# Moving the normalisation and the reciprocal of a cross-attention step behind a mask product on VectorE

## The chip, the core and the metric

The kernel runs on one core of one Trainium2 chip. Five engines work side by side, each through its own list of instructions in order, and meet by semaphores only: TensorE (PE; its weight loads are listed as PEld), VectorE (DVE), ScalarE (ACT), GpSimd (POOL) and SyncE (SP), whose queue here issues the DMA transfers. The metric is the device time of one execution in microseconds (us). Before the change the median of three runs is 1001.11 us (1000.71 to 1002.61).

## The reference

A perceiver layer: cross attention of 32 queries against 257 context rows for each of 128 batches, then a self attention over the 32 rows, then a mixture of experts. The change lies in the first part:

```
x = x + _L0_xattn_ref(_layernorm(x, axis=-1), ctx_1024, ctx_1024, fside_SxS2_0)
# with
q = queries.reshape(B, L, H, -1); k = keys.reshape(B, S, H, -1); v = values.reshape(B, S, H, -1)
scores = jnp.einsum('blhe,bshe->bhls', q, k)
A = jax.nn.softmax(scale * scores, axis=-1)
A = A * mask
out = jnp.einsum('bhls,bshd->blhd', A, v)
```

Here B = 128, L = 32, S = 257, H = 16 heads of 8 channels. All is float32.

## The kernel before

The cross attention works through 16 tiles of 8 batches. A tile has two halves (h = 0, 1) of four batches; a batch is one step j, and `at` = j % 4 is its place in the half. All order is written out by hand: each engine has a function `steps(t, fresh, final)` which lists its part of a tile's eight steps; tiles 1 to 14 are one loop body (`Fori`), tiles 0 and 15 stand outside it.

What a step does, with the lines that the profile names:

- TensorE `scores` (L402): four products fill SC, the four PSUM banks with the scores of one batch. There is one SC, so they wait until the four exponentials of the batch before have read it.
- VectorE `maxima` (L605): two reductions over SC, each for two of the four groups of heads.
- ScalarE `exponentials` (L545): four, from SC into E with the row sums in den. Each is followed in the trace by a short read of its accumulator.
- TensorE `turn_probs` (L415): four transposes into ETP for each of two pairs of groups, (j, 0) in the same step, (j, 1) in the next one.
- VectorE `keep_probs` (L614): multiplies ETP by the transposed mask into Et. In step j it does first (j - 1, 1), then (j, 0).
- TensorE `weigh_values` (L434): 16 recorded parts of eight products of Et with the values, two steps behind.
- TensorE `turn_keys` (L383), ScalarE `keep_keys` (L526): the keys of a later batch.

Once per half, spread over its steps:

- at = 0: VectorE `norm_stats`, `norm_mean`, `norm_var` (L579, L585, L592) for the queries of the half after, then GpSimd's power (L307) gives xrs. TensorE `turn_last` (L422) and VectorE `keep_last` (L622) treat context row 257 of the half before.
- at = 1: VectorE `invert` (L625, the reciprocal of the softmax sums of the half before) and `normalise` (L599, xn of the half after). TensorE has `weigh_last` (L446, 32 recorded parts) between `weigh_values` and the transposes, and `turn_queries` (L389), which transposes xn, at the end of its step.
- at = 2: ScalarE `keep_sums` (L551), `keep_keys`, and `keep_queries` (L533, Qt), then GpSimd `place_queries` (L332, Qbd), which the scores of the half after need; TensorE `turn_out` (L456), VectorE `own_outputs` (L634, which uses the reciprocal).

The waits that concern the moved instructions: `normalise` waits for xrs and for the transpose of the xn before; it raises `xn_sb`, for which TensorE's `turn_queries` and SP's reload of xh wait. `invert` raises `rden_set`, for which `own_outputs` and, at the start of a later half, ScalarE's `exponentials` wait.

Of the kernel before, what the change touches and what calls it, by code (L numbers as in the profile page):

```python
# [34 lines left out]
def perceiver_layer(nc, x, ctx, fmask, Wq, bq, Wk, bk, Wv, bv, Wo, bo, gate_w, w1, b1, w2, b2, ln_g, ln_b, out):  # L35
    with ExitStack() as es:
# [66 lines left out]
        with ExitStack() as s1:  # L103
# [85 lines left out]
            def batch_before(t, j, n=1):  # L189

                return (t, j - n) if j >= n else (t - 1, j + TB - n)

            def half_after(t, h):

                return (t, 1) if h == 0 else (t + 1, 0)

            def half_before(t, h):

                return (t, 0) if h == 1 else (t - 1, 1)
# [376 lines left out]
            def _(dve):  # L576
                def norm_stats(t, h):
                    dve.wait_ge(x_in[h], 16 * (t + 1))
                    dve.bn_stats(xstat[:, :], xh[:, h, :]).then_inc(xstat_sb, 1)  # L579

                def norm_mean(t, h):
                    m = 2 * t + h
                    dve.wait_ge(xstat_sb, m + 1)
                    dve.nop(nofuse=True)
                    dve.bn_aggr(xmv[:, :], xstat[:, :]).then_inc(xmean_sb, 1)  # L585

                def norm_var(t, h, first=False):
                    m = 2 * t + h
                    dve.wait_ge(xmean_sb, m + 1)
                    if not first:  # L590
                        dve.wait_ge(xrs_sb, m)
                    dve.tensor_scalar(xvar[:, :], xmv[:, 1:2], EPS_LN, None, ALU.add).then_inc(xvar_sb, 1)  # L592

                def normalise(t, h, first=False):
                    m = 2 * t + h
                    dve.wait_ge(xrs_sb, m + 1)
                    if not first:
                        dve.wait_ge(qt_ps, m)
                    dve.tensor_scalar(xn[:, :], xh[:, h, :], xmv[:, 0:1], xrs[:, 0:1], ALU.subtract, ALU.mult).then_inc(xn_sb, 1)  # L599

                def maxima(t, j):
                    b = TB * t + j
                    dve.wait_ge(sc_ps, b + 1)
                    for s in range(2):
                        dve.tensor_reduce(neg_max[:, j % 2, 2 * s:2 * s + 2], SC[:, 2 * s:2 * s + 2, 0:S], AX.X, ALU.max,  # L605
                                          negate=True).then_inc(max_sb, 1)

                def keep_probs(t, j, s, first=False):

                    n = 2 * (TB * t + j) + s  # L610
                    dve.wait_ge(et_ps, n + 1)
                    if not first:
                        dve.wait_ge(av_ps, TB * t + j - 1)
                    dve.tensor_tensor(Et[:, 2 * (j % 2) + s, :, :, :].rearrange("p u k c -> p (u k c)"), ETP[s][:, :],  # L614
                                      mask_T[:, :, :, :].rearrange("p u k c -> p (u k c)"), ALU.mult).then_inc(et_sb, 1)

                def keep_last(t, h):
                    m = 2 * t + h
                    dve.wait_ge(lastt_ps, m + 1)
                    if not (isinstance(t, int) and m == 0):  # L620
                        dve.wait_ge(av_full, m)
                    dve.tensor_tensor(last_Et[0:HB * NQ, :], LAST, mask_last[:, :], ALU.mult).then_inc(lastt_sb, 1)  # L622

                def invert(t, h):
                    dve.reciprocal(rden[:, :], den[:, h, :]).then_inc(rden_set, 1)  # L625

                def own_outputs(t, h):

                    m = 2 * t + h
                    dve.wait_ge(o_ps, m + 1)  # L630
                    dve.wait_ge(rden_set, m + 1)
                    if h == 0 and not (isinstance(t, int) and t == 0):
                        dve.wait_ge(o_t, t)
                    dve.tensor_tensor(O_n[:, :, HB * NQ * h:HB * NQ * (h + 1)].rearrange("p d u -> p u d"),  # L634
                                      OT.rearrange("p (u d) -> p u d", d=DK),
                                      rden[:, :].unsqueeze(2).to_broadcast([P, HB * NQ, DK]), ALU.mult).then_inc(o_n, 1)

                def turn_tile(t):

                    dve.wait_ge(o_n, 2 * t + 2)  # L640
                    if not (isinstance(t, int) and t == 0):
                        dve.wait_ge(x1, t)
                    dve.transpose(O_t[:, :, :].rearrange("p d l -> p (d l)"), O_n[:, :, :].rearrange("p d u -> p (d u)")).then_inc(o_t, 1)

                def steps(t, fresh, final):
                    for j in range(TB):
                        h, at = j // HB, j % HB
                        more = not (final and h == 1)
                        behind = not (fresh and h == 0)
                        if at == 0 and more:  # L650
                            norm_stats(*half_after(t, h))
                        maxima(t, j)
                        if at == 1 and behind:
                            invert(*half_before(t, h))
                        if at == 1 and more:
                            normalise(*half_after(t, h))
                        if at == 0 and more:
                            norm_mean(*half_after(t, h))
                        if not (fresh and j == 0):
                            keep_probs(*batch_before(t, j), 1, first=fresh and j <= 2)  # L660
                        if at == 0 and more:
                            norm_var(*half_after(t, h))
                        if at == 0 and behind:
                            keep_last(*half_before(t, h))
                        if at == 2 and behind:
                            own_outputs(*half_before(t, h))
                        if at == 3 and behind and h == 0:
                            turn_tile(t - 1)
                        keep_probs(t, j, 0, first=fresh and j <= 1)
# [44 lines left out]
                dve.wait_ge(dve_set, 9)  # L714
                dve.wait_ge(cleared, 2)
                run_tiles(steps, dve)
                keep_probs(T - 1, TB - 1, 1)
                keep_last(T - 1, 1)
# [953 lines left out]
```

## Time and profile before

| | before |
|---|---|
| median of 3 runs | 1001.11 us |
| profiled execution, its own time | 1002.61 us |
| its span | 1000.9 us |
| TensorE busy | 829.2 us (83%) |
| VectorE busy | 817.7 us (82%) |
| ScalarE busy | 661.4 us (66%) |
| GpSimd busy | 448.3 us (45%) |
| mean granted TensorE clock | 0.968 of full speed |

The span runs from the first to the last recorded instruction of the profiled execution. A row of the timeline has the start, the time in us (of all that are merged into it), the engine, the line and what is written and read; in brackets the idle time ahead of it and the instruction that ended it. The ends of matmuls are modelled, so their starts are the better evidence. Where a VectorE instruction follows another without waiting, its start can lie before the end of the one ahead.

### The profile page before, as it was taken

Reading aid. Unit: us, or ns where it says so; the run is one execution under the profiler, and the core shown is the slowest. Engines: PE = TensorE matmul, PEld = TensorE weight load, DVE = VectorE, ACT = ScalarE, POOL = GpSimd, SP = SyncE. Lnnn points to the kernel's source line nnn. Section 1 sums busy time; section 2 is a strip of 40 time slices with the busy share of each in tenths; the row PEclk is TensorE's granted clock in tenths of the full one; section 3 lists DMA queues with packets and bytes.
Section 4 is the critical chain, followed back from the end, with each engine's and each line's share of the span. In section 5 each row is a group of like instructions: output and inputs, shape, how many; then the busy total and the mean of one; then the engine's idle time right before and its main releaser. Section 6 shows DMA issues by size and latency. Waiting matters only on the chain. (4 is left out here: it accounts for less than half of the span.)

```text
span 1000.9 us, 29733 instructions
## 1 busy us (share of the span) xinstructions
PE 829.2 (83%) x9453; PEld 669.2 (67%) x9453; DVE 817.7 (82%) x2087; ACT 661.4 (66%) x2102; POOL 448.3 (45%) x437
## 2 busy tenths in 40 slices
PE   4888888888888888888588888887988988988892
PEld 2555555655565565555488888886888877877782
DVE  4788888888888888887588888774899999999994
ACT  3676666666766666666376666663677777677674
POOL 3222222222221222221354444443488778787885
PEclk9999999999999999999798999898999999999997
DMA  3221111111111111114000000000000000000000
GB/s 89 70 68 48 37 48 35 48 37 45 47 39 48 37 48 35 48 34 139 1 2 0 0 0 0 0 0 1 1 7 5 10 5 10 5 5 10 5 6 17
DMA packets 32695, 27.26 MB, mean 27 GB/s; under 512 B 3548, under 2 KB 32408, under 8 KB 32664
## 3 DMA queue, kind: packets, MB, share of 16 engines
q1 hardware_dynamic: 32664, 26.87, 9.2%
q8 instruction: 17, 0.28, 0.1%
q14 instruction: 14, 0.11, 0.0%
HBM read 24.76 MB, written 2.10 MB: 27 GB/s over the span
## 5 line engine op out<-in xcount | busy, mean ns | idle before, releaser
L545 ACT ACTIVATE E<-SC,neg_max 128x257 f32<-128x257 f32 x512 | 235.9, 474 | 135.1 <-DVE neg_max L605 135.1
L415 PE MATMUL ETP<-ident,E 128*128 128x128 f32 x1024 | 166.0, 288 | 65.4 <-ACT E L545 54.1
L614 DVE TENSOR_TENSOR Et<-ETP,mask_T 128x512 f32<-128x512 f32 x256 | 172.7, 685 | 54.3 <-PE ETP L415 49.9
L605 DVE TENSOR_REDUCE neg_max<-SC 128x2 f32<-128x514 f32 x256 | 165.4, 688 | 29.5 <-PE SC L402 26.0
L415 PEld LDWEIGHTS ETP<-ident,E 128*128 128x128 f32 x1024 | 108.3, 142 | 120.3 <-issue 87.9
L1337 PE MATMUL PO<-W,hid 128*128 128x128 f32 x1024 | 137.9, 278 | 18.8 <-ACT hid L1378 18.7
L1402 ACT ACTIVATE Y<-Z,zb,zs 128x128 f32<-128x128 f32 x256 | 111.0, 485 | 60.1 <-DVE zb L1557 60.1
L1337 PEld LDWEIGHTS PO<-W,hid 128*128 128x128 f32 x1024 | 131.2, 192 | 29.0 <-issue 21.6
L1326 PE MATMUL PH<-xT,W 128*128 128x256 f32 x512 | 136.1, 389 | 0.5 <-ACT xT L1370 0.5
L1378 ACT ACTIVATE hid<-PH,b1c 128x256 f32<-128x256 f32 x256 | 105.5, 463 | 20.0 <-PE PH L1326 18.5
L332 POOL TENSOR_TENSOR Qbd<-Qt,hh_scaled 128x512 f32<-128x512 f32 x32 | 40.8, 1276 | 142.6 <-ACT Qt L533 142.6
L545 ACT ACTIVATION_READ_ACCUMULATOR E<-SC,neg_max 128x1 f32 x512 | 103.8, 203 | 0.0
L402 PE MATMUL SC<-Kt,Qbd 32*128 32x257 f32 x1024 | 93.2, 433 | 2.5 <-DVE out_bias L708 0.6
L1326 PEld LDWEIGHTS PH<-xT,W 128*128 128x128 f32 x512 | 88.3, 193 | 10.0 <-ACT xT L1370 0.9
L434 PE MATMUL AV<-Et,V 128*32 128x128 f32 x2048 | 83.5, 279 | 0.1
L1228 POOL TENSOR_TENSOR XB<-xn,b2r 128x512 f32<-128x512 f32 x64 | 81.4, 1275 | 0.8 <-DVE xn L1453 0.8
L1234 POOL TENSOR_TENSOR zr<-zv,neg_half 128x8 f32<-128x8 f32 x32 | 60.0, 1875 | 39.6 <-DVE zv L1543 39.6
L1567 DVE TENSOR_TENSOR U<-Y,gr 128x512 f32<-128x512 f32 x64 | 71.2, 1112 | 5.4 <-POOL acc L1240 2.9
L307 POOL TENSOR_TENSOR xrs<-xvar,neg_half 128x1 f32<-128x1 f32 x32 | 17.6, 550 | 127.3 <-DVE xvar L592 127.3
L434 PEld LDWEIGHTS AV<-Et,V 128*32 128x32 f32 x2048 | 49.9, 109 | 32.6 <-DVE Et L614 31.9
L1086 PE MATMUL PY<-Wo,Oc 128*128 128x128 f32 x256 | 40.0, 320 | 29.5 <-DVE Oc L853 29.5
L402 PEld LDWEIGHTS SC<-Kt,Qbd 32*128 32x128 f32 x1024 | 41.1, 185 | 28.2 <-ACT E L545 22.6
(163 smaller groups left out, 1563.9 us busy)
## 6 DMA issues: line engine op xcount, KB each, us to landing
V<-in_ctx_dram SPq DMA_DIRECT2D x64, 256.0 KB, 2.7
xh<-in_x_dram SPq DMA_DIRECT2D x32, 64.0 KB, 2.2
last_rep<-in_ctx_dram SPq DMA_DIRECT2D x128, 2.0 KB
X<-in_x_dram SPq DMA_DIRECT2D x32, 64.0 KB
out_dram<-Xo SPq DMA_DIRECT2D x64, 32.0 KB, 1.5
W<-in_L_ffn_w_dram SPq DMA_DIRECT2D x1, 1024.0 KB
W<-in_L_ffn_w_dram SPq DMA_DIRECT2D x2, 512.0 KB
b2r<-in_L_ffn_b_dram SPq DMA_DIRECT2D x1, 512.0 KB
```

Of the source, the lines that this page charges most:

```text
L402: i = pe.matmul(SC[:, g, 0:S], Qbd[r, j // HB, j % HB, :, :].rearrange("p q l -> p (q l)"), Kt[r, j, :], start=True, stop=True)
L415: i = pe.transpose(ETP[s][:, c:c + P], E[:, j // HB, NQ * (j % HB) + 2 * s + u, k * P:(k + 1) * P], ident[:, :])
L434: i = pe.matmul(AV[32 * g:32 * g + 32, j % HB, :], V[:, j, k, 32 * g:32 * g + 32], Et[:, 2 * (j % 2) + g // 2, g % 2, k, :], start=(j % HB ...
L545: i = act.activation(E[:, h, at, :], SC[:, u, 0:S], ACT.Exp, bias=neg_max[:, j % 2, u:u + 1], accum_out=den[:, h, at:at + 1])
L605: dve.tensor_reduce(neg_max[:, j % 2, 2 * s:2 * s + 2], SC[:, 2 * s:2 * s + 2, 0:S], AX.X, ALU.max, negate=True).then_inc(max_sb, 1)
L614: dve.tensor_tensor(Et[:, 2 * (j % 2) + s, :, :, :].rearrange("p u k c -> p (u k c)"), ETP[s][:, :], mask_T[:, :, :, :].rearrange("p u k c ...
L1228: pool.tensor_tensor(XB[:, 2 * p:2 * p + 2, :, :], xn[:, :, :].unsqueeze(1).to_broadcast([P, 2, 2, D]), b2r[:, 2 * p:2 * p + 2, :].unsquee ...
L1326: i = pe.matmul(PH[x % 2][:, a, :], W1[:, x, a * P:(a + 1) * P], xT[:, :], start=True, stop=True)
L1337: i = pe.matmul(PO[p % 2][:, 2 * (x % 2) + e, :], hid[:, x % 2, a, e * P:(e + 1) * P], W2[:, x, a, :], start=(a == 0), stop=(a == FH - 1))
L1378: i = act.activation(hid[:, x % 2, a, :], PH[x % 2][:, a, :], ACT.Gelu, bias=b1c[:, FH * x + a:FH * x + a + 1])
L1402: i = act.activation(Y[:, p % 2, k, :], Z[:, p, k, :], ACT.Identity, scale=zs[:, p // 2, f:f + 1], bias=zb[:, p // 2, f:f + 1])
L1567: dve.tensor_tensor(U[:, k, :, :].rearrange("p (x e) d -> p x e d", x=2), Y[:, k, :, :].rearrange("p (x e) d -> p x e d", x=2), gr[:, 2 * ...
```

## The change

In VectorE's `steps` the two calls of the second step of a half move from ahead of the first `keep_probs` to behind it. Instructions, waits and buffers stay the same; TensorE, ScalarE, GpSimd and SP keep their lists.

```
                         maxima(t, j)
-                        if at == 1 and behind:
-                            invert(*half_before(t, h))
-                        if at == 1 and more:
-                            normalise(*half_after(t, h))
                         if at == 0 and more:
                             norm_mean(*half_after(t, h))
                         if not (fresh and j == 0):
...
                             norm_var(*half_after(t, h))
                         if at == 0 and behind:
                             keep_last(*half_before(t, h))
+                        if at == 1 and behind:
+                            invert(*half_before(t, h))
+                        if at == 1 and more:
+                            normalise(*half_after(t, h))
                         if at == 2 and behind:
                             own_outputs(*half_before(t, h))
```

VectorE in the loop body, second step of a half, as a difference (Et is the masked transpose, xn the normalised queries, rden the reciprocal; REGISTER_ALU and ISA rows are bookkeeping of the loop):

```order
 L605 TENSOR_REDUCE neg_max<-SC 128x2 [waits sc_ps]
 L605 TENSOR_REDUCE neg_max<-SC 128x2
+L611 REGISTER_ALU
+L614 TENSOR_TENSOR Et<-ETP,mask_T 128x512 [waits av_ps,et_ps]
 L625 RECIPROCAL rden<-den 128x16
 L599 TENSOR_SCALAR xn<-xh,xmv,xrs 128x128 [waits qt_ps,xrs_sb]
-L611 REGISTER_ALU
-L614 TENSOR_TENSOR Et<-ETP,mask_T 128x512 [waits av_ps,et_ps]
 L611 ISA
 L614 TENSOR_TENSOR Et<-ETP,mask_T 128x512 [waits av_ps,et_ps]
```

One product with the mask, that of the batch before, now stands ahead of the pair; the one of the batch itself stays behind it. The same piece occurs in every half; in the first half of tile 0 there is no reciprocal, and in the last half of tile 15 no xn.

TensorE in the same step, the end of its list (the same before and after), up to the scores of the next step:

```order
L415 MATMUL ETP<-ident,E 128x128 [waits et_sb,exp_sb]
L415 MATMUL ETP<-ident,E 128x128 x3
L383 MATMUL MISC<-ident,V 128x128 [waits kt_sb,ctx_in3]
L383 MATMUL MISC<-ident,V 128x128
L389 MATMUL MISC<-ident,xn 128x128 [waits xn_sb]
L402 MATMUL SC<-Kt,Qbd 128x257 [waits exp_sb,kt_sb]
L402 MATMUL SC<-Kt,Qbd 128x257 x3
```

Nothing moves here; the transpose that reads xn stands directly ahead of the scores.

## Rows read from the trace of the kernel before

**Rows 1.** Busy time by stretch: start:end, us, engines, granted clock, DMA share, GB/s.
```profile
100.00:200.00 100.00, 85.19 (x1417) 58.26 (x1415) 82.51 (x166) 69.44 (x271) 25.10 (x32) 1.00 0.14 42
```

**Rows 2.** Waits from 30 to 480 us: total, times, longest.
```profile
ACT E L545 <- DVE neg_max L605: 125.9, 125, 1.6
...
PEld SC L402 <- ACT E L545: 22.6, 112, 0.3
```

**Rows 3.** Timeline of one step with at = 0: start, us, instruction.
```profile
204.32 0.72 PE L402 MATMUL SC<-Kt,Qbd 32*128 32x257 f32 x8
...
205.84 0.48 ACT L545 ACTIVATE E<-SC,neg_max 128x257 f32<-128x257 f32 x1 [1.06 <-DVE neg_max L605]
...
207.20 0.48 ACT L545 ACTIVATE E<-SC,neg_max 128x257 f32<-128x257 f32 x1
...
207.82 0.72 PE L402 MATMUL SC<-Kt,Qbd 32*128 32x257 f32 x8
```

**Rows 4.** Timeline of VectorE in the step with at = 1 and after it.
```profile
208.61 1.29 DVE L605 TENSOR_REDUCE neg_max<-SC 128x2 f32<-128x514 f32 x2 [0.24 <-PE SC L402]
...
209.82 0.24 DVE L625 RECIPROCAL rden<-den 128x16 f32<-128x16 f32 x1
...
209.98 0.25 DVE L599 TENSOR_SCALAR xn<-xh,xmv,xrs 128x128 f32<-128x128 f32 x1
...
210.61 1.29 DVE L614 TENSOR_TENSOR Et<-ETP,mask_T 128x512 f32<-128x512 f32 x2 [0.38 <-PE ETP L415]
...
212.18 1.29 DVE L605 TENSOR_REDUCE neg_max<-SC 128x2 f32<-128x514 f32 x2 [0.28 <-PE SC L402]
```

**Rows 5.** Timeline of TensorE in the same step.
```profile
209.92 1.22 PE L415 MATMUL ETP<-ident,E 128*128 128x128 f32 x8
...
211.09 0.14 PEld L389 LDWEIGHTS MISC<-ident,xn 128*128 128x128 f32 x1
...
211.19 0.27 PE L389 MATMUL MISC<-ident,xn 128*128 128x128 f32 x1
...
211.40 0.72 PE L402 MATMUL SC<-Kt,Qbd 32*128 32x257 f32 x8
```

**Rows 6.** Timeline, from xn to its transpose in the two later stages.
```profile
481.90 0.60 DVE L815 TENSOR_SCALAR xn<-X,mv,rs 128x128 f32<-128x128 f32 x2 [0.82 <-POOL rs L919]
...
482.56 0.29 PEld L1029 LDWEIGHTS PA<-ident,xn 128*128 128x128 f32 x2 [4.84 <-DVE xn L815]
...
691.08 0.60 DVE L1453 TENSOR_SCALAR xn<-X,mv,rs 128x128 f32<-128x128 f32 x2 [0.82 <-POOL rs L1221]
...
691.80 0.29 PEld L1294 LDWEIGHTS PA<-ident,xn 128*128 128x128 f32 x2 [3.57 <-issue]
```

**Rows 7.** Timeline, the transpose of xn and the scores in tile 15, outside the loop.
```profile
452.02 0.27 PE L389 MATMUL MISC<-ident,xn 128*128 128x128 f32 x1
...
452.31 0.71 PE L402 MATMUL SC<-Kt,Qbd 32*128 32x257 f32 x8
```

**Rows 8.** Timeline of ScalarE in the step with at = 2.
```profile
211.89 0.31 ACT L533 ACTIVATE Qt<-MISC 128x128 f32<-128x128 f32 x1
...
212.91 0.48 ACT L545 ACTIVATE E<-SC,neg_max 128x257 f32<-128x257 f32 x1 [0.71 <-DVE neg_max L605]
```

**Rows 9.** Timeline of the first half, with the clock still at its lower level.
```profile
24.21 0.34 DVE L599 TENSOR_SCALAR xn<-xh,xmv,xrs 128x128 f32<-128x128 f32 x1
...
25.93 0.23 PEld L389 LDWEIGHTS MISC<-ident,xn 128*128 128x128 f32 x1
...
26.49 1.24 PE L402 MATMUL SC<-Kt,Qbd 32*128 32x257 f32 x8
...
30.60 0.72 PE L402 MATMUL SC<-Kt,Qbd 32*128 32x257 f32 x8
```

**Rows 10.** Timeline of TensorE, a wait for exponentials and what is queued behind.
```profile
203.49 0.65 PE L415 MATMUL ETP<-ident,E 128*128 128x128 f32 x4 [0.78 <-ACT E L545]
...
203.97 0.38 PE L383 MATMUL MISC<-ident,V 128*128 128x128 f32 x2
```

More of the change, by code:

```diff
@@ L652, in steps @@
                         maxima(t, j)
[L653 to L656, printed above, removed]
                         if at == 0 and more:
@@ L664, in steps @@
                             keep_last(*half_before(t, h))
+                        if at == 1 and behind:
+                            invert(*half_before(t, h))
+                        if at == 1 and more:
+                            normalise(*half_after(t, h))
                         if at == 2 and behind:
```

## The prediction

> **What bounds the kernel now.** I read four views: the stages' busy table, the waits of the first stage, the timeline of two steps, and each engine's rows around the moved instructions. The change lies in the first stage, the 128 steps that end at about 475 us. There no engine is full: of 100 us TensorE is busy 85, VectorE 83, ScalarE 69, at a granted clock of 1.00 (the higher of its two levels, 2.4 GHz) [rows 1]. So the stage is bound by a chain through several engines. The waits name it: ScalarE waits 125.9 us for the maxima, at all but every step, and the weight load of the scores 22.6 us for exponentials, 112 times [rows 2].
>
> One step of the chain [rows 3]: the scores start on TensorE at 204.32, the first exponential, which ends a wait of 1.06 us for VectorE's maxima, at 205.84, the fourth at 207.20, and it ends at 207.68; the next scores start at 207.82, since SC has one set of banks and all four exponentials must have read it. That is 3.50 us, and none of it is slack: 1.52 through the scores and the first maximum to the first exponential, 1.84 for four, 0.14 back. Whatever starts the scores later makes the stage longer by as much; whatever moves another instruction inside its cover does nothing.
>
> **What the two moved instructions do now.** In the step with at = 1 (second of a half) `invert` (0.24 us) and `normalise` (0.25 us) follow the maxima, which end at 208.61 + 1.29 = 209.90. They run from 209.82 to 209.98 + 0.25 = 210.23. Then VectorE stands idle 0.38 us until 210.61, for transposes [rows 4]: TensorE has the small products of `weigh_last` to do in this step and reaches the transposes for both `keep_probs` only at 209.92 [rows 5]. So both instructions lie wholly inside a wait for TensorE. xn is complete at 210.23, and TensorE asks for it at 211.09 (weight load of `turn_queries`): 0.86 us of slack. The next scores, behind it in TensorE's queue, start at 211.40.
>
> **The change part by part.** Both instructions now stand behind the first of the two `keep_probs`.
>
> (a) The first `keep_probs` gains nothing. It starts at 210.61 because its transposes come then; with 0.33 us less ahead of it, VectorE only waits 0.33 us longer. Worth 0.
>
> (b) `normalise` finishes later. The first `keep_probs` begins at 210.61; with the 0.69 us that an undisturbed one takes it ends at 211.30. The pair behind it today took from 209.90 (end of the maxima) to 210.23, 0.33 us; the reciprocal starts about 0.08 before its predecessor ends. So xn is complete at 211.30 + 0.33 = 211.63, 1.40 us later than now and 0.54 us after the time at which TensorE asks for it.
>
> The Trainium skill ("VectorE: DVE Perf Modes", section "The DRAIN you can't avoid") says that the next vector operation does not start until the pipeline is empty, and then that one which is not held starts earlier. The rows show the overlap of 0.08 us; by the strict form at both borders xn would come about 0.16 us later and the sum below would be 5 us larger. The row is taken.
>
> (c) TensorE waits for it. From the end of xn to the weight load that uses it, two rows are at hand: 481.90 + 0.60 = 482.50 to 482.56, and 691.08 + 0.60 = 691.68 to 691.80 [rows 6]. So 0.06 to 0.12 us. The weight load falls at 211.69 to 211.75, and the transpose (now 0.10 behind its load, 211.09 to 211.19) between 211.69, if it starts with its load, and 211.88, if somewhat behind it.
>
> (d) The scores are queued behind the transpose. Its start is 0.20 us ahead of theirs in the loop (211.19 to 211.40, rounded down) and 0.29 in a tile outside the loop (452.02 to 452.31) [rows 5, 7]. The 0.14 us from the last exponential to the scores is shorter than what this step shows (its exponentials follow the maxima by the same distances, which puts their end at 207.68 + 3.50 = 211.18, and the scores come 0.22 later), so the transpose already sets this start by a little. The scores then start between 211.69 + 0.20 = 211.89 and 211.88 + 0.29 = 212.17, in place of 211.40: a delay of 0.49 to 0.77 us. I take 0.64, a load at 211.73, its transpose at 211.83, and 0.21 behind that the scores at 212.04.
>
> (e) Nothing behind it takes that back. In the next step ScalarE copies the sums, the keys (behind the transpose) and Qt up to 211.89 + 0.31 = 212.20, and then waits 0.71 us for the maxima [rows 8]; keys and Qt move by about the same 0.64 and stay ahead of the exponential, which moves too. Qbd, which GpSimd makes from Qt, is wanted two steps later. The second `keep_probs` follows xn at about 211.55 and ends near 212.24; the maxima of the next step start at 212.18 now [rows 4] and would have to be at 212.82 by the scores alone, so VectorE adds nothing. The reciprocal is used in the next step on VectorE and a half later on ScalarE. SP waits on xn to reload xh and by its queue is past that wait only after the weighing that comes two steps later. GpSimd waits for neither instruction.
>
> (f) How often. Two halves in 16 tiles, less the last: `normalise` runs 31 times in the steps. In the first (t = 0, h = 0) there is no `weigh_last` and TensorE is late: xn runs from 24.21 to 24.55 and its weight load comes only at 25.93 [rows 9]. Behind one product of 0.69 us xn would be complete near 25.3, still ahead of it. Thirty are exposed. In the last half only the reciprocal moves: the 0.16 us between its start and the next instruction's today is covered by the 0.28 us for which VectorE then waits for scores.
>
> **Sum.** 30 x 0.64 = 19.2 us; by the bounds 30 x 0.49 = 14.7 to 30 x 0.77 = 23.1. The profiled execution took 1002.61 us (span 1000.9 and 1.7 around it), so it would be 1021.8. It was the slowest of the three shown, 1.50 above the median of 1001.11; on the median the change gives 1020.3 us, which I predict.
>
> **Rivals.**
> *TensorE is not held.* If the scores could go past the waiting transpose, or the transpose could be served late, only VectorE's own order would count: its second `keep_probs` ends at 212.24 and can let the maxima start at about 212.16 to 212.24, against 212.18. That costs 0 to 0.06 us each, at most 1.8 us: 1001.1 to 1002.9. Against it: at 203.49 TensorE has been idle 0.78 us for an exponential, and the transposes of values behind it (L383), for which all was ready, start only at 203.97, after it [rows 10]. The queue is kept in order. The Trainium skill ("TensorE: Matmul & The Clock Gate", the table of specifications) says that this queue can pull weight loads ahead of matmuls in flight; if the scores' load passed the waiting transpose it would save one load's lead, about 0.1 us of each delay or 3 us in all, while the scores themselves still wait. 6%.
>
> *Faster.* The first `keep_probs` might gain what the pair gives up, and with it VectorE the end of its step. This decides only if its transposes are ready before 210.23; they let the product start at 210.61 [rows 4]. Should they be early, and xn too, the scores could start 0.14 after the exponentials in place of 0.22: 30 x 0.08 = 2.4 us, 998.7. Against it is the idle 0.38 in each loop half that I looked at. 3%.
>
> *Much slower.* A gap of about 0.5 us on TensorE is new. If the granted clock fell to its lower level (1.2 GHz), a step would be that of 26.49 to 30.60, 4.11 us, in place of 3.50 [rows 3, 9]: 120 steps x 0.61 = 73 us, 1094. The idle of 0.78 us for exponentials occurs in a step at clock 1.00 all along, so I give 2%.
>
> *The same mechanism with another size.* Two instructions with waits between which VectorE's queue may stall, or a slower wake-up of TensorE: up to 0.9 us each, 27 us, 1028. Part of the likeliest case's tail.
>
> **How the numbers follow.** The likeliest case, TensorE held by xn, has 89%; the three rivals 6, 3 and 2. Its bounds give 1015.8 to 1024.2; I widen to 1014 to 1027, since the modelled ends of matmuls leave 0.1 us open in each of 30. A measurement of this kernel tells about 0.2% (2 us) from none. Slower by more than that: 89 + 2 = 91%; the same: the 6 of the first rival, 6%; faster 3%.
>
> **What would show it.** In the changed kernel's waits: TensorE's weight load L389 waits for VectorE's xn L599, about 0.5 to 0.6 us each, some 16 us in 30, where no such wait stands now. The idle ahead of the first `keep_probs` in that step grows from 0.38 to about 0.7 us. VectorE's wait for the scores in the step behind grows from 0.28 to about 0.6. The stage's last scores start about 19 us later, the stages behind it keep their length. Wrong: if L389 shows no wait (a), (b) is mis-sized; if it waits and the scores of that step are still 3.58 us after the ones before, then (d) fails; if the other three steps of a half grow shorter than 3.50, (e) does.

## The result, and the profile after the change

The changed kernel takes 1017.89 us (median of 4 runs, 1016.33 to 1019.23), the kernel before 1001.77 us in the runs beside it: a ratio of 1.0161, 95% interval 1.0141 to 1.018, or about 16.1 us slower. The profiled execution took 1017.28 us (span 1015.6, mean granted clock 0.972), 14.7 us more than that of before.

The waits of the cross-attention stage, from 30 to 495 us (who waits, for whom: us in total, times, longest):

```profile
ACT E L545 <- DVE neg_max L605: 129.8, 125, 1.6
...
DVE neg_max L605 <- PE SC L402: 29.6, 90, 0.5
...
PEld SC L402 <- ACT E L545: 17.9, 84, 0.4
PEld MISC L389 <- DVE xn L599: 17.3, 30, 0.7
```

Against [rows 2] one line is new: the weight load of the transpose of the queries, L389, waits for xn, 30 times, 17.3 us in all. And the scores' own weight load waits for exponentials 84 times in place of 112: in the 28 loop halves that are missing, what it waits behind is no longer ScalarE.

VectorE and TensorE in a step with at = 1 of the changed kernel, the counterparts of [rows 4] and [rows 5] (start, us, instruction, in brackets the idle time ahead and what ended it):

```profile
199.95 0.71 PE L402 MATMUL SC<-Kt,Qbd 32*128 32x257 f32 x8
...
202.04 1.22 PE L415 MATMUL ETP<-ident,E 128*128 128x128 f32 x8
...
202.73 0.69 DVE L614 TENSOR_TENSOR Et<-ETP,mask_T 128x512 f32<-128x512 f32 x1 [0.71 <-PE ETP L415]
...
203.34 0.24 DVE L625 RECIPROCAL rden<-den 128x16 f32<-128x16 f32 x1
203.50 0.25 DVE L599 TENSOR_SCALAR xn<-xh,xmv,xrs 128x128 f32<-128x128 f32 x1
203.67 0.68 DVE L614 TENSOR_TENSOR Et<-ETP,mask_T 128x512 f32<-128x512 f32 x1
203.81 0.14 PEld L389 LDWEIGHTS MISC<-ident,xn 128*128 128x128 f32 x1 [0.57 <-DVE xn L599]
203.81 0.33 PE L389 MATMUL MISC<-ident,xn 128*128 128x128 f32 x1 [0.33 <-DVE xn L599]
...
204.07 0.31 PEld L402 LDWEIGHTS SC<-Kt,Qbd 32*128 32x128 f32 x8
204.07 0.72 PE L402 MATMUL SC<-Kt,Qbd 32*128 32x257 f32 x8
...
204.86 1.29 DVE L605 TENSOR_REDUCE neg_max<-SC 128x2 f32<-128x514 f32 x2 [0.50 <-PE SC L402]
...
205.59 0.48 ACT L545 ACTIVATE E<-SC,neg_max 128x257 f32<-128x257 f32 x1 [0.85 <-DVE neg_max L605]
```

Read it with the start of the transposes for the mask products, L415, as zero: 209.92 before and 202.04 here. Both times the first product starts 0.69 us later: the pair that no longer stands ahead of it bought nothing, and VectorE's idle time ahead of the product grew from 0.38 to 0.71 us. xn ends at 203.75, which is +1.71; before it was +0.31. TensorE wanted it at about +1.17. The transpose of xn starts at +1.77, and the scores at +2.03 in place of +1.48. From scores to scores this step is 4.12 us against 3.58, so 0.54 us per half, and 30 x 0.54 = 16.2 us.

The step shown stands for all. Over tiles 1 to 15 the timeline has 119 distances from scores to scores. The median of the 30 from at = 1 to at = 2 went from 3.57 to 4.12 us; the other 89 add up to 314.6 us before and to 314.7 after. From the first scores of tile 1 to the last of tile 15 it is 421.8 us before and 437.9 after.

The following stage begins 16.7 us later. Here is xn of the self attention (source line 815: shortest, median and longest duration in ns, first and last start), first for the kernel before, then for the changed one:

```profile
L815 DVE TENSOR_SCALAR xn<-X,mv,rs x32: 248/333/1115, 481.9 to 658.7; 128x128 f32 x24, 128x128 f32<-128x128 f32 x8
```

```profile
L815 DVE TENSOR_SCALAR xn<-X,mv,rs x32: 248/333/1115, 498.6 to 674.3; 128x128 f32 x24, 128x128 f32<-128x128 f32 x8
```

The span grew by 14.7 us only. The 2.0 us between are in the two later stages, whose code and order are the same; the last section says what they go with.

### The profile page after: what moved, and what is told of

Same layout as the page of the kernel before. It is cut to its first block and busy times, and to the rows that moved or that the text cites. A ratio compares the mean times of both kernels' runs of the same rounds, so it can differ in the third digit from the quotient of the medians.

```text
span 1015.6 us, 29733 instructions
## 1 busy us (share of the span) xinstructions
PE 833.8 (82%) x9453; PEld 668.7 (66%) x9453; DVE 818.2 (81%) x2087; ACT 664.7 (65%) x2102; POOL 448.4 (44%) x437
## 5 line engine op out<-in xcount | busy, mean ns | idle before, releaser
L614 DVE TENSOR_TENSOR Et<-ETP,mask_T 128x512 f32<-128x512 f32 x256 | 175.3, 685 | 64.6 <-PE ETP L415 60.2
L415 PE MATMUL ETP<-ident,E 128*128 128x128 f32 x1024 | 166.4, 289 | 65.1 <-ACT E L545 53.1
L415 PEld LDWEIGHTS ETP<-ident,E 128*128 128x128 f32 x1024 | 108.8, 142 | 120.1 <-issue 87.9
L526 ACT ACTIVATE Kt<-MISC 128x256 f32<-128x256 f32 x128 | 49.2, 384 | 22.2 <-PE MISC L389 10.1
```

What stands on the lines that cost most here:

```text
L415: i = pe.transpose(ETP[s][:, c:c + P], E[:, j // HB, NQ * (j % HB) + 2 * s + u, k * P:(k + 1) * P], ident[:, :])
```

## Experiments

Each kernel ran beside the kernel before on the same chip, experiments 1 to 4 on one and 5 to 8 on another. Differences in us are those of the two medians. "Start of stage 2" is the first start of line 815 in the kernel's trace; before it is 481.9 us. It is free of what the later stages add. It does contain the first 30 us, in which TensorE's products change from a longer to a shorter time, not at the same point in each trace; experiment 7 shows what that is worth (up to 1.3 us). Where it matters I give the distance over tiles 1 to 15 instead, 421.8 us before and 437.9 in the changed kernel.

**1. The reciprocal alone.** Ahead of the mask products stays `normalise`, `invert` goes behind the first.

```
 maxima(t, j)
-if at == 1 and behind: invert(*half_before(t, h))
 if at == 1 and more: normalise(*half_after(t, h))
 ... first keep_probs ...
+if at == 1 and behind: invert(*half_before(t, h))
```

> The reciprocal alone stands behind the first product with the mask; xn stays ahead of it, as before the change. Theory (TensorE waits for xn): xn is ready 0.86 us early as before, nothing is held, within 1 us of the kernel before. Rival (VectorE's own step is what got longer; each moved instruction costs by its length): half of the 16 us, about +8.

Measured: 1001.6 us, ratio 1.0001 (0.9988 to 1.0015). Start of stage 2 at 482.0, 0.1 later. Moving the reciprocal costs nothing. A price by length on VectorE (+8) is out.

**2. xn alone.**

```
 maxima(t, j)
 if at == 1 and behind: invert(*half_before(t, h))
-if at == 1 and more: normalise(*half_after(t, h))
 ... first keep_probs ...
+if at == 1 and more: normalise(*half_after(t, h))
```

> xn alone is moved, the reciprocal stays in VectorE's idle time ahead. Theory: xn ends 0.16 us earlier than in the changed kernel (one instruction fewer between the product and its end), the hold shrinks from 0.55 to 0.39 us in each of 30 halves, +11.7 us against before, 4.8 less than the change. Rival (cost by length on VectorE): about +8. If the hold were a fixed price of a wait on TensorE and did not follow xn's end: +16.

Measured: 1015.11 us, ratio 1.0137 (1.0117 to 1.0157), +13.5 us; start of stage 2 at 496.3, +14.4. So xn carries the cost. Taking the reciprocal out of its way lowered the stage's cost by 2.3 us, where 4.8 were expected. The timeline of its step shows why:

```profile
201.92 0.69 DVE L614 TENSOR_TENSOR Et<-ETP,mask_T 128x512 f32<-128x512 f32 x1 [0.55 <-PE ETP L415]
...
202.53 0.34 DVE L599 TENSOR_SCALAR xn<-xh,xmv,xrs 128x128 f32<-128x128 f32 x1
...
202.92 0.14 PEld L389 LDWEIGHTS MISC<-ident,xn 128*128 128x128 f32 x1 [0.49 <-DVE xn L599]
...
203.18 0.72 PE L402 MATMUL SC<-Kt,Qbd 32*128 32x257 f32 x8
```

Directly behind the product xn takes 0.34 us, not 0.25. The same stands in experiment 1, where it directly follows the maxima: the median of its 32 is 339 ns, against 254 before. In experiment 2 it ends 0.95 us after the product's start, in the changed kernel 1.02. Leaving the reciprocal out of the way brings xn 0.07 us earlier and not 0.16, and the hold follows: the expectation had the mechanism right and the time of an instruction behind a long one wrong.

**3. The changed order on VectorE, with TensorE's transpose of xn behind the next scores.**

```
 for j in range(TB):            # TensorE
     scores(t, j, ...)
+    if at == 2 and not (final and h == 1): turn_queries(*half_after(t, h))
 ...
         turn_keys(*batch_after(t, j, 2))
-        if at == 1 and not (final and h == 1): turn_queries(*half_after(t, h))
```

> The changed kernel, with TensorE's transpose of xn behind the scores of the next step in place of ahead of them; the waits are the same. Theory: the scores are held no longer, the 16 us go, and the step could even lose the 0.08 us by which the transpose delays it; but ScalarE's keys then wait for the later transpose, which may cost the first exponential about 0.1 us. So between -2.4 and +2 us against before, about 1001. Rival (VectorE's order costs by itself): stays at +16.

Measured: 1000.08 us, ratio 0.9986 (0.997 to 1.0002); start of stage 2 at 481.0, 0.9 earlier than before. VectorE has the changed order word for word, and the whole cost is gone. The step in its timeline:

```profile
210.27 0.69 DVE L614 TENSOR_TENSOR Et<-ETP,mask_T 128x512 f32<-128x512 f32 x1 [0.71 <-PE ETP L415]
...
210.98 0.31 PEld L402 LDWEIGHTS SC<-Kt,Qbd 32*128 32x128 f32 x8 [0.20 <-ACT E L545]
210.99 0.72 PE L402 MATMUL SC<-Kt,Qbd 32*128 32x257 f32 x8
211.04 0.26 DVE L599 TENSOR_SCALAR xn<-xh,xmv,xrs 128x128 f32<-128x128 f32 x1
...
211.63 0.14 PEld L389 LDWEIGHTS MISC<-ident,xn 128*128 128x128 f32 x1 [0.33 <-DVE xn L599]
...
211.81 1.28 DVE L605 TENSOR_REDUCE neg_max<-SC 128x2 f32<-128x514 f32 x2
...
212.00 0.39 ACT L526 ACTIVATE Kt<-MISC 128x256 f32<-128x256 f32 x1 [0.58 <-PE MISC L389]
212.28 0.27 ACT L533 ACTIVATE Qt<-MISC 128x128 f32<-128x128 f32 x1
212.53 0.48 ACT L545 ACTIVATE E<-SC,neg_max 128x257 f32<-128x257 f32 x1
```

The scores start while xn is still being computed, and they wait for exponentials again. ScalarE's keys now wait 0.58 us for the later transpose, and the first exponential follows Qt without idle time, 1.54 us after the scores against 1.52 in [rows 3]: that edit has used up ScalarE's slack. Over tiles 1 to 15 the steps at = 2 take 3.54 us in the mean against 3.50 before, about 1 us in all.

**4. The changed order, with the products for row 257 behind the first transposes.**

```
 weigh_values(*batch_before(t, j, 2))
-if at == 1 and behind: weigh_last(*half_before(t, h))
 ...
 turn_probs(*batch_before(t, j), 1, ...)
+if at == 1 and behind: weigh_last(*half_before(t, h))
```

> The changed kernel, with TensorE's 32 products for context row 257 behind the transposes of the first product with the mask in place of ahead of them. Theory: these transposes are then ready when the maxima end, the product starts about 209.8 instead of 210.6 in the old time frame, xn ends about 210.85, before TensorE asks for it at 211.09: the 16 us go, within 1.5 us of before. That shows that the cost needs two things, the new order and the late transposes. Rival (TensorE's wait for xn is a fixed cost of the order on VectorE): stays at +16.

Measured: 1006.0 us, ratio 1.0054 (1.0033 to 1.0075), start of stage 2 at 485.5, +3.6. Twelve of the 16 us go, but 4.4 stay where at most 1.5 were expected. In its trace no one waits for line 599:

```profile
209.29 1.29 DVE L605 TENSOR_REDUCE neg_max<-SC 128x2 f32<-128x514 f32 x2 [0.24 <-PE SC L402]
...
210.32 1.08 PE L446 MATMUL AV<-last_Et,last_bd 128*32 128x128 f32 x32
...
210.50 0.68 DVE L614 TENSOR_TENSOR Et<-ETP,mask_T 128x512 f32<-128x512 f32 x1
...
211.26 0.25 DVE L599 TENSOR_SCALAR xn<-xh,xmv,xrs 128x128 f32<-128x128 f32 x1
211.33 0.42 PEld L415 LDWEIGHTS ETP<-ident,E 128*128 128x128 f32 x4 [0.20 <-DVE Et L614]
...
211.93 0.14 PEld L389 LDWEIGHTS MISC<-ident,xn 128*128 128x128 f32 x1
```

The product now starts with the end of the maxima, without idle time, as the expectation had it, and xn ends at 211.51, 0.42 us before TensorE comes for it. The hold is gone; something else is left over.

**5. The same edit of TensorE on the kernel before.**

```
 # TensorE; VectorE as before the change
-if at == 1 and behind: weigh_last(*half_before(t, h))
 turn_probs(*batch_before(t, j), 1, ...)
+if at == 1 and behind: weigh_last(*half_before(t, h))
```

> The kernel before, with TensorE's 32 products for row 257 behind the first set of transposes. With both edits 4.4 us were left over. Theory A: that rest is TensorE's own, since the products start 0.17 us later behind a switch of instructions and push the second transposes; it is then here too, +4.4. Theory B: the rest is from the new order on VectorE; then +0 here.

Measured: 1007.29 us, ratio 1.006 (1.0038 to 1.0081), start of stage 2 at 486.7, +4.8. The rest of the fourth experiment is TensorE's own; theory A holds. The step's scores and the next ones in this trace, with VectorE's order as before:

```profile
209.71 0.72 PE L402 MATMUL SC<-Kt,Qbd 32*128 32x257 f32 x8
...
213.44 0.72 PE L402 MATMUL SC<-Kt,Qbd 32*128 32x257 f32 x8
```

That is 3.73 us for the step against 3.58. Over tiles 1 to 15 it is 426.5 us here and 426.4 in experiment 4, so on this order of TensorE VectorE's two orders cost the same, and what stayed in experiment 4 is no part of the change. (The start of stage 2 differs by 1.2 us between the two; that comes from the first tile.)

**6. xn behind both products.**

```
 ... first keep_probs ...
 if at == 1 and behind: invert(*half_before(t, h))
-if at == 1 and more: normalise(*half_after(t, h))
 ...
 keep_probs(t, j, 0, ...)
+if at == 1 and more: normalise(*half_after(t, h))
```

> xn stands behind both products with the mask, the reciprocal between them. Theory (the scores are held from the end of xn on, one for one): the second product adds its 0.60 us of start distance to xn's end, so the hold grows from 0.55 to 1.15 us, 30 x 1.15 = +34.5 us against before, about 1036. Rival (a wait of TensorE in that place has a fixed price): stays at +16.

Measured: 1039.54 us, ratio 1.0382 (1.0361 to 1.0404), +37.6 us; start of stage 2 at 518.6, +36.7. In its timeline:

```profile
210.75 0.69 DVE L614 TENSOR_TENSOR Et<-ETP,mask_T 128x512 f32<-128x512 f32 x1 [0.71 <-PE ETP L415]
...
212.07 0.34 DVE L599 TENSOR_SCALAR xn<-xh,xmv,xrs 128x128 f32<-128x128 f32 x1
...
212.46 0.33 PE L389 MATMUL MISC<-ident,xn 128*128 128x128 f32 x1 [0.96 <-DVE xn L599]
212.72 0.72 PE L402 MATMUL SC<-Kt,Qbd 32*128 32x257 f32 x8
213.50 1.29 DVE L605 TENSOR_REDUCE neg_max<-SC 128x2 f32<-128x514 f32 x2 [1.10 <-PE SC L402]
```

xn ends 1.66 us after the first product's start, 0.64 later than in the changed kernel; the step is 4.75 us (its scores start at 207.97, the next at 212.72), 0.63 longer than there. The hold follows the end of xn one for one, which a fixed price for the wait would not. The sum of 34.5 was short for two reasons. xn takes 0.34 us here in place of 0.25, and the first half is exposed too: there xn runs from 26.57 to 26.91 and TensorE waits for it, while in the changed kernel it was ready in time. In the trace the scores behind that first transpose start 0.9 us later than in the changed kernel:

```profile
26.96 0.47 PE L389 MATMUL MISC<-ident,xn 128*128 128x128 f32 x1 [0.61 <-DVE xn L599]
27.37 1.24 PE L402 MATMUL SC<-Kt,Qbd 32*128 32x257 f32 x8
```

**7. The two moved instructions in the other order.** In the changed kernel `normalise` comes first, then `invert`.

```
 ... first keep_probs ...
-if at == 1 and behind: invert(*half_before(t, h))
 if at == 1 and more: normalise(*half_after(t, h))
+if at == 1 and behind: invert(*half_before(t, h))
```

> The changed kernel with the two moved instructions swapped: xn first, the reciprocal behind it. In the run that moved xn alone, xn directly behind a product took 0.34 us in place of 0.25 and ended 0.07 us earlier than behind the reciprocal. Theory: the same here, a hold of 0.47 us, 30 x 0.47 = +14.1 us, 2 less than the change. If the reciprocal's 0.24 us counted in full: +9.

Measured: 1016.33 us, ratio 1.0146 (1.0125 to 1.0166), +14.4 us; start of stage 2 at 495.0, +13.1. xn takes 0.34 us again and ends 0.94 us after the product's start:

```profile
200.66 0.69 DVE L614 TENSOR_TENSOR Et<-ETP,mask_T 128x512 f32<-128x512 f32 x1 [0.71 <-PE ETP L415]
201.26 0.34 DVE L599 TENSOR_SCALAR xn<-xh,xmv,xrs 128x128 f32<-128x128 f32 x1
201.52 0.25 DVE L625 RECIPROCAL rden<-den 128x16 f32<-128x16 f32 x1
```

The full price of the reciprocal (+9) is out. Against the changed kernel the intervals overlap, so the runs alone settle nothing; the traces do. Over tiles 1 to 15 it is 435.7 us, as in experiment 2 (435.7) and 2.2 less than in the changed kernel, 0.08 us in each half. The stage is 3.6 us shorter because the first tile is too: its third scores start earlier and take the short time already. Here they are, first in this trace, then in the changed kernel's:

```profile
25.80 0.72 PE L402 MATMUL SC<-Kt,Qbd 32*128 32x257 f32 x8
```

```profile
26.48 1.24 PE L402 MATMUL SC<-Kt,Qbd 32*128 32x257 f32 x8
```

By the end of tile 0 that has grown to 1.3 us, of which 0.08 are xn's. It is no effect of the order: experiment 4 shows the early form, experiment 2, whose xn ends as early as here, the late one.

**8. The kernel before with the late transpose of xn.** The TensorE edit of experiment 3 by itself, VectorE as before the change.

```
     scores(t, j, ...)
+    if at == 2 and not (final and h == 1): turn_queries(*half_after(t, h))
 ...
-        if at == 1 and not (final and h == 1): turn_queries(*half_after(t, h))
```

> The kernel before, with TensorE's transpose of xn behind the scores of the next step, as in the run that had both. Theory: the scores lose the 0.08 us by which the transpose delays them, 31 x 0.08 = 2.4 us, less what ScalarE's later keys cost (0.03 us in the trace of the run that had both, 1 us): -1.5, about 1000, at the edge of what can be told. It should equal the run with both edits within 1 us, since the order on VectorE then costs nothing. Rival (VectorE's order gains or costs by itself): the two differ by over 2 us.

Measured: 999.92 us (12 runs), ratio 0.9978 (0.9966 to 0.9989); start of stage 2 at 480.6, 1.3 us earlier. It is the one version whose whole interval lies below the kernel before, by 2.0 us or 0.2% on the medians. It agrees with experiment 3 (1000.08), so VectorE's order is worth nothing that these runs can tell once TensorE doesn't ask for xn between two batches. Of this kernel's TensorE:

```profile
209.71 1.22 PE L415 MATMUL ETP<-ident,E 128*128 128x128 f32 x8
210.77 0.38 PE L383 MATMUL MISC<-ident,V 128*128 128x128 f32 x2
211.12 0.72 PE L402 MATMUL SC<-Kt,Qbd 32*128 32x257 f32 x8
211.77 0.33 PE L389 MATMUL MISC<-ident,xn 128*128 128x128 f32 x1
```

From transposes to scores it is 1.41 us, against 1.48 in [rows 5]: the 0.07 us by which the transpose had delayed them.

## Why the prediction came out as it did

The predicted 1020.3 us is 2.4 us above the measured median, which lies inside the stated range; on the medians the change is 16.1 us against the 19.2 of the sum. By its steps:

- (a), the first product gains nothing: shown. It starts 0.69 us after the transposes in both kernels, the idle ahead of it went from 0.38 to 0.71 us (about 0.7 was expected), and experiment 4 is the counterproof: with early transposes it does start with the end of the maxima.
- (b), xn 1.40 us later, at +1.71 in the transposes' frame: exactly so. The reciprocal starts at 203.34, 0.08 before the product ends at 203.42. Of the two statements in the Trainium skill ("VectorE: DVE Perf Modes", section "The DRAIN you can't avoid"), that the next operation waits until the pipeline is empty and that one which is not held starts earlier, the trace bears out the second.
- (c), the wait of TensorE: its weight load came 0.06 us after xn's end, the lower of the two rows, where I took 0.10; and the transpose started with its load and not 0.10 behind. This is the term that was too large: the transpose was put at +1.91 and came at +1.77, 0.14 us or 4.2 us in 30.
- (d), the scores behind the transpose: 0.26 us from start to start, against the 0.21 that I took (range 0.20 to 0.29), which gives 1.5 us back. With both the hold was put at 0.64 us and measured 0.55, within the bounds of 0.49 to 0.77. The two errors have opposite signs; that the median came within 0.3% owes something to that. Experiment 3 shows that the queue behind the transpose is the whole of the cost: with the same order on VectorE and the scores ahead of the transpose, nothing of it is left.
- (e), nothing is taken back: shown. The next step's maxima follow the scores by 0.79 us, and the step from 204.07 to 207.57 is 3.50 us as before; so are the other 89 distances together, to 0.1 us. VectorE waits 0.50 us there, where I had put 0.6.
- (f), thirty halves: the new wait occurs 30 times. In the first half xn ran from 24.80 to 25.14, and its transpose came at 26.13; before the change it came at 26.14.
- The sum was also to hold for the profiled execution: 1021.8 against 1017.28. Of the 4.5 us, 19.2 - 16.7 = 2.5 are the size of the hold and 2.0 the later stages, which I had taken as fixed.

Of the rivals, "TensorE is not held" and "faster" are excluded by the 30 waits on L389. The scores' weight load did not pass the waiting transpose either: it starts at 204.07 with the scores, 0.26 us behind the transpose. The steps at = 0, 2 and 3 kept their length, with a granted clock of 1.00 from 30 to 480 us, so the large loss did not come.

The price of that last rival was misread, though. [Rows 9] are headed as taken at the clock's lower level, but the profile gives a granted clock of 1.00 for the first 30 us too (the number ahead of the last two, which are the DMA share and GB/s; the kernel before):

```profile
0.00:30.00 30.00, 14.86 (x83) 9.37 (x84) 13.66 (x41) 11.40 (x34) 12.01 (x29) 1.00 0.30 89
```

The lower level there is an inference from the products' times (scores of 1.24 us in place of 0.72). And the step of 4.11 us is slow in its first half only: its transposes at 28.67 take 0.69 us for four, against 0.66 in the steps of the loop. So 0.61 us is rather too low for a step that has the longer times throughout; no trace shows such a step in the loop.

## What to carry to other kernels

Before a short instruction is moved on one engine, look up when its consumer asks for it, and what stands behind that consumer: 0.25 us of work that sat in an idle gap with 0.86 us of slack cost 0.54 us per use once it came 1.40 us later, since TensorE's queue held the scores behind the waiting transpose. If a late producer can't be avoided, try the consumer behind the instruction that the critical chain waits for; here that took the whole cost away, and was worth 2.0 us even without the change, though it used up ScalarE's slack. An engine's idle time ahead of an instruction is no reserve for that instruction if it waits for another engine: what is taken out of the gap only makes the gap longer.

## What the runs showed of the hardware beyond that

- xn (128x128) took 0.25 us behind the reciprocal and 0.34 directly behind a product of 128x512 (experiments 2, 6 and 7) or behind the maxima (experiment 1). In the steps shown it starts about 0.08 us before its predecessor's end. The chain of reciprocal and xn behind a product was therefore only 0.07 us longer than xn alone.
- The transpose of xn starts 0.10 us behind its weight load and lasts 0.27 us where it follows the transposes of keys without a gap. Behind a wait for xn it was recorded as starting together with its load and 0.33 us long; the same in experiment 8, where it stands behind the scores and waits for nothing.
- The runs of one kernel spread over some 2 to 6 us, and the mean granted clock of a run goes with it on the whole: among 36 runs of the kernel before beside the experiments the slowest, 1005.06 and 1005.01 us, had 0.966, the fastest, 999.55 and 999.66, 0.970 and 0.971. In the profiled executions the granted clock falls to its lower level only from the end of the cross attention on, for 66.2 us in the trace of before and 59.1 us in that of the change, and the later stages are 519.0 and 517.0 us long. The other eight traces fall in line: 59 to 63 us at the lower level where these stages took 517.1 to 517.8 us (experiments 4, 5, 7), 66 where they took 519.0 to 519.2 (experiments 1, 2, 6), 70 where they took 520.2 and 521.1 (experiments 3, 8). So the 2.0 us go with the clock and not with the order of the change; no run sets the clock by itself.
